# Two float32r passes on split operands for the sums, means and residuals of an encoder tower, with the norm's scale in the deviation's exponent

### What does this kernel compute?

```python
x = emb[tokens] * jnp.sqrt(jnp.float32(D_MODEL)) + pos_enc[None, :S, :]      # 128 sequences of 128 tokens, D 128
for i in range(LAYERS):                                                      # 4 layers
    q = jax.nn.elu((x @ Wq[i] + bq[i]).reshape(B, S, HEADS, -1)) + 1.0       # 8 heads of 16
    k = jax.nn.elu((x @ Wk[i] + bk[i]).reshape(B, S, HEADS, -1)) + 1.0
    v = (x @ Wv[i] + bv[i]).reshape(B, S, HEADS, -1)
    key_sum = jnp.sum(k, axis=-1, keepdims=True)
    weighted = jnp.sum(k * v, axis=-1, keepdims=True)
    ctx = q * weighted / (q * key_sum + EPS_ATTN)
    attn = ctx.reshape(B, S, D_MODEL) @ Wo[i] + bo[i]
    x = _layer_norm(x + attn, ln1_g[i], ln1_b[i])                            # (x - m) * rsqrt(v + eps) * g + b
    h = jax.nn.relu(x @ W1[i] + b1[i]) @ W2[i] + b2[i]                       # 128 -> 512 -> 128
    x = _layer_norm(x + h, ln2_g[i], ln2_b[i])
h = x
h = h + gated_linear_attention(_layernorm(h))   # 4 heads, 128 steps, group norm, gate
h = h + switch_ffn(_layernorm(h))               # 16 experts, one a token, capacity 1.2 N / 16
```

### Which lines change?

- The sums over a head, the means of the squares and of the head's output (576 products of 512 columns) become two float32r passes each: with the high half and with the low half of the moving operand. The constant matrices get float32r copies.
- The high halves are made by ScalarE: a second `Square` written as float32r, and a `Copy` of k and of k * v. The low halves are subtracted by VectorE (squares) and by GpSimd (k and k * v).
- The norm's gain g goes into the exponent of the deviation, exp(-0.5 ln(var + eps) + ln|g|), and only its sign is left in the weights. The residual matrices are then exact in float32r, and their third pass (256 in all) goes.
- The orders TURNS, CUT and BANK are other ones, GpSimd's among them. Some semaphores are merged, and some buffers of the FFN's chunks take the place of weights that are no longer needed after they are split.

```diff
 TURNS = {      # all four strings, CUT, BANK and BANK_X are replaced
...
+        a_hi = per_stream("a_hi", [P, TILE], F32R)
+        a_lo = per_stream("a_lo", [P, TILE], F32R)
+        kv_hi = per_stream("kv_hi", [P, TILE], F32R)
+        kv_lo = per_stream("kv_lo", [P, TILE], F32R)
...
+        kf_hi, kf_lo, sq_hi, sq_lo = a_hi, a_lo, a_hi, a_lo
...
             def sums(it, s, l):                                # TensorE
+                n = it * LAYERS + l + 1
                 b = psum.hold(pe, s, "ksum", l, it, s_tu[s], 2 * LAYERS, 2 * l + 1)
-                pe.wait_ge(s_elu[s], it * (2 * LAYERS) + 2 * l + 1)
-                pe.matmul(b[:], head_sum[:], kf[s][:], start=True, stop=True).then_inc(s_sum[s], 1)
+                pe.wait_ge(p_hi[s], split_no(it, "k", l))
+                pe.matmul(b[:], head_sum_r[:], kf_hi[s][:], start=True, stop=False)
+                yield
+                pe.wait_ge(p_lo[s], split_no(it, "k", l))
+                pe.matmul(b[:], head_sum_r[:], kf_lo[s][:], start=False, stop=True).then_inc(s_sum[s], 1)
                 yield
...                                                             # kv in the same way
             def mix(it, s, l):
-                product(z, "res1", l, x_hi[s], x_lo[s], start=True, stop=False)
+                part(z, "res1", l, 0, x_hi[s], start=True)
+                part(z, "res1", l, 0, x_lo[s])
...
             def var(it, s, n, name, l):
                 b = psum.hold(pe, s, name, l, it, s_rs[s], 2 * PER_Y, 2 * n + 1)
-                pe.wait_ge(s_sq[s], it * PER_Y + n + 1)
-                pe.matmul(b[:], mean_all[:], sq[s][:], start=True, stop=True).then_inc(s_var[s], 1)
+                pe.wait_ge(p_hi[s], split_no(it, "sq", n))
+                pe.matmul(b[:], mean_all_r[:], sq_hi[s][:], start=True, stop=False)
+                yield
+                pe.wait_ge(p_lo[s], split_no(it, "sq", n))
+                pe.matmul(b[:], mean_all_r[:], sq_lo[s][:], start=False, stop=True).then_inc(s_var[s], 1)
                 yield
...                                                             # down (res2) as mix, ovar (mean_v) as var
             def sums(it, s, l):                                # ScalarE
+                act.wait_ge(s_elu[s], it * (2 * LAYERS) + 2 * l + 1)
+                act.activation(kf_hi[s][:], kf[s][:], ACT.Copy).then_inc(p_hi[s], 1)
+                yield
+                act.wait_ge(s_kv[s], n)
+                act.activation(kv_hi[s][:], kv[s][:], ACT.Copy).then_inc(p_hi[s], 1)
+                yield
...
             def square(it, s, n, b, shift):
                 act.wait_ge(s_z[s], it * PER_Y + n + 1)
+                act.activation(sq_hi[s][:], b[:], ACT.Square, bias=shift).then_inc(p_hi[s], 1)
+                yield
                 act.activation(sq[s][:], b[:], ACT.Square, bias=shift).then_inc(s_sq[s], 1)
                 yield
...                                                             # outs (the head's output) in the same way
-            def deviation(it, s, n, b, eps):
+            def deviation(it, s, n, b, eps, log_gain=0.0):
...
-                act.activation(rs[s][:], rs[s][:], ACT.Exp, scale=-0.5).then_inc(s_rs[s], 1)
+                act.activation(rs[s][:], rs[s][:], ACT.Exp, scale=-0.5, bias=log_gain).then_inc(s_rs[s], 1)
...
             def gain(l):                                       # VectorE, once
                 if l:
-                    g = col(l - 1, "ln2_g")
+                    g = sign[:, 2 * l - 1:2 * l]
...
             def normed(it, s, n, b, shift, dst, hi=None, lo=None):
+                dve.wait_ge(p_hi[s], split_no(it, "sq", n))
+                dve.wait_ge(s_sq[s], it * PER_Y + n + 1)
+                dve.tensor_tensor(sq_lo[s][:], sq[s][:], sq_hi[s][:].bitcast(F32), ALU.subtract).then_inc(p_lo[s], 1)
+                yield
...                                                             # ovar in the same way
+            def sums(it, s, l):                                # GpSimd
+                pool.wait_ge(s_elu[s], it * (2 * LAYERS) + 2 * l + 1)
+                pool.wait_ge(p_hi[s], split_no(it, "k", l))
+                pool.tensor_tensor(kf_lo[s][:], kf[s][:], kf_hi[s][:].bitcast(F32), ALU.subtract) \
+                    .then_inc(p_lo[s], 1)
+                yield
+                pool.wait_ge(s_kv[s], it * LAYERS + l + 1)
+                pool.wait_ge(p_hi[s], split_no(it, "kv", l))
+                pool.tensor_tensor(kv_lo[s][:], kv[s][:], kv_hi[s][:].bitcast(F32), ALU.subtract) \
+                    .then_inc(p_lo[s], 1)
+                yield
+
             def stage(it, s, name):
+                if name[0] == "sums" and POOL_LOS:             # POOL_LOS = True
+                    yield from sums(it, s, name[1])
```

More of the change, by code:

```diff
@@ L50 @@
 XSLOTS = 8
+POOL_LOS = True
 FAR = 1.0e6
@@ L72 @@
     "pe": (
[L73 to L76, removed]
+        "aeeecaceaaacaaaeeeacaceeaecaaceecccxaaaaaeaaxaaeeeeceaaceeecceaecacxcceeaaececaaxaeeaaceaeeaaexeaeaa"
+        "aaaaaaceeaeeexbaeeeebbbeaeabbaaebababeaebabaaexbebeaaeebbbbbbbbaaabaaxaebabaaeeeaeaeeebbebbeaxababab"
+        "bebabaxaabbaababbbabbbebbdxaaabaabaaaadddbbaaddbbdaxdadbbabdbbdadbaxdbabaadddddddbbbbbddbbbbadadbaab"
+        "aaaaxdddaadbbdxdbdbdadbdbbbbddxbbddddbdaddddbbbbbddbbbb"),
     "act": (
-        "eeccacaeecccaaeeaceacaxeecaaaacccccecaeaaeeeeeaaceccxaaeaeaeacexaccaaeeacaecceacceabeebaeeaebebaaeeb"
-        "abebaeeaeebbeebbeeabaaxbbaabaabeeeaaxbbeabeabebaeababebabaeaeeabbbdxadaabbaaddbbaadbddabbaadxdddaaab"
-        "abaadbddbbddbbabaabddabdbxadadbabdbdadadbbbbaadb"),
+        "eecceecaeacaecaccaaececaaeeaaeecccxaacaaccccceaeaeaaeeeeeaxcceaaeecaceaaceaaeaaeexccaaceeaaaaeecceae"
+        "caceebbeabebaaeeeabbaeaebbaeaxbbeaaebbebeeebeaeabaabbaabaaeebbebeabxabbaeabbeaeabbeaabbbaaebbbxeaaaa"
+        "bebeaaddbadadbbaaabddaabbddabbddxbdbaaddaadbbabaadadbbbddbbaaddadabdxbddbabddbbadadbbdadbbadadaaddbb"
+        "bb"),
     "dve": (
[L82 to L85, removed]
+        "aaceaeeeaaaacaaeaecaaeecaexaaeaccceccecccxccccaxccaaeacceeeaaceeaaaeecacaeaexceaexaaeacccccccccccecc"
+        "eccccecaccccccccccbbbxabaaebbbbaaebaabaeabbaaexbaebbbaeeeeaeaeeeeeebxexeabbeebaaaebbbbbeaebababaaeea"
+        "baeeaeeebbebeeeeaexeeeexeaeaeeaeeeeeeebeddbdbdbadddbdbadbbdbadbdbaxbdxbadddabbbaaaaaaaaadaabaadadbdb"
+        "bxadxddddabadbdbdbbabadbbaaadadadaaabaaaaaaaaaabbbaaaaaaaaadxddd"),
     "pool": (
-        "axxcxcccxxxexxbaeaeaaed"),
+        "eaaexaaeaexccccbbaabxbbaaxxeeeeddbbxdddbbxaxaaa"),
 }
@@ L91 @@
     "pe": [None, ('var2', 3), ('qkv', 2)],
-    "act": [None, ('var2', 3), ('var2', 1)],
-    "dve": [None, ('var2', 3), ('up', 1)],
-    "pool": [None, 'outs', ('var2', 2)],
+    "act": [None, ('down', 3), ('var2', 1)],
+    "dve": [None, ('up', 3), ('qkv', 2)],
+    "pool": [None, 'decay', ('mix', 1)],
 }
@@ L103 @@
 BANK = [
-    "664232432402651521234321760061011617650457235567230322660157135320575",
-    "772473254627422610163701362513534232270664366624027057605731352307070",
-    "704606102362412741004104132015356240107234761535231514070351061542144",
+    "167110747175716515413316503105156176756514702173501505051375530735155",
+    "152432032061042576551063064371274006206272063063064072550642451020054",
+    "746244670602411406346374313231631231263473424747126737325437331436635",
 ]
-BANK_X = "1651443702504617"
+BANK_X = "3546251104132202"
 class Banks:
@@ L261, in build @@
         mean_v = sbuf("mean_v", [P, P])
+        head_sum_r = sbuf("head_sum_r", [P, P], F32R)
+        mean_all_r = sbuf("mean_all_r", [P, P], F32R)
+        mean_v_r = sbuf("mean_v_r", [P, P], F32R)
         causal = sbuf("causal", [P, P])
@@ L295, in build @@
         res2 = sbuf("res2", [P, LAYERS, D])
-        split_w = {n: [sbuf(f"{n}_{part}", [P, LAYERS, w], F32R) for part in ("hi", "lo")]
-                   for n, w in (("q", D), ("k", D), ("v", D), ("up", DFF), ("res1", D), ("res2", D))}
+        split_w = {n: [sbuf(f"{n}_{part}", [P, LAYERS, w], F32R) for part in parts_]
+                   for n, w, parts_ in (("q", D, ("hi", "lo")), ("k", D, ("hi", "lo")), ("v", D, ("hi", "lo")),
+                                        ("up", DFF, ("hi", "lo")), ("res1", D, ("hi",)), ("res2", D, ("hi",)))}
         res3 = sbuf("res3", [P, D])
+        gains = sbuf("gains", [P, 2 * LAYERS])
+        mag = sbuf("mag", [P, 2 * LAYERS])
+        sign = sbuf("sign", [P, 2 * LAYERS])
+        log_gain = sbuf("log_gain", [P, 2 * LAYERS])
         gqs = sbuf("gqs", [P, P])
@@ L389, in build @@
         const2 = sem("const2")
+        prep_mag = sem("prep_mag")
         prep_pe = sem("prep_pe")
@@ L399, in build @@
         rows_in = each("rows_in")
-        embT = each("embT")
+        turned = each("turned")
         x0 = each("x0")
@@ L407, in build @@
         s_sum = each("s_sum")
+        p_hi = each("p_hi")
+        p_lo = each("p_lo")
         s_tu = each("s_tu")
@@ L427, in build @@
         g_o = each("g_o")
-        g_h2 = each("g_h2")
```

(69 more changed lines are left out.)

52 lines of the change are left out of this document (31 added, 21 removed).

### What does the profiler show before the change?

How to read it: one execution, slowest core, us unless ns; L and a number is a source line. 1 busy time by engine, 2 the same in 40 slices (tenths; PEclk the granted TensorE clock), 3 DMA queues, 4 the chain that set the end, 5 groups by cost and what they waited for, 6 DMA issues and landing times.

```text
span 2675.3 us, 31690 instructions
## 1 busy us (share of the span) xinstructions
PE 2485.7 (93%) x9826; PEld 1540.9 (58%) x9826; DVE 1803.6 (67%) x4517; ACT 1583.0 (59%) x2677; POOL 454.3 (17%) x469
## 2 busy tenths in 40 slices
PE   4799999999999999999999999999999999999743
PEld 3455656566565666656556565666666666565432
DVE  4456667666676666766667766777777777686554
ACT  2466666666666666666666665666666666665410
POOL 2102000200200200020020021114112222211245
PEclk9899999999999999999999999999999999999856
DMA  9400000000000000000000002112101110211123
GB/s 201 70 0 17 9 9 2 19 9 10 20 8 9 15 6 6 4 15 6 9 15 6 9 12 59 37 52 49 37 27 39 33 30 21 50 34 30 30 62 102
DMA packets 116298, 78.72 MB, mean 29 GB/s; under 512 B 19156, under 2 KB 111194, under 8 KB 116133
## 3 DMA queue, kind: packets, MB, share of 16 engines
q1 hardware_dynamic: 95844, 56.58, 8.8%
q0 software_dynamic: 13952, 16.54, 3.4%
q10 hardware_dynamic: 6336, 3.58, 0.5%
HBM read 47.35 MB, written 41.62 MB: 33 GB/s over the span
## 4 chain that ended last, share of the span: by engine, by line
PE 89%; DVE 3%; issue 2%; ACT 2%; DMA 2%; SPq 2%; POOL 1%; ACTq 0%; POOLq 0%; DVEq 0%
PE bank L691 30%; PE bank L776 16%; PE bank L744 9%; PE bank L812 5%; PE bank L793 4%; PE bank L738 4%; PE bank L726 4%; PE bank L730 4%; PE bank L821 3%; PE bank L910 1%; PE bank L843 1%; PE bank L844 1%; PE bank L832 1%; PE bank L799 1%; PE bank L785 1%
## 5 line engine op out<-in xcount | busy, mean ns | idle before, releaser
L776 PE MATMUL bank<-hid,w2s 128*128 128x512 f32 x1024 | 486.1, 594 | 0.0
L957 ACT ACTIVATE hid<-bank,zb 128x512 f32<-128x512 f32 x512 | 338.5, 684 | 119.6 <-PE bank L691 115.6
L1691 POOL DMA_INDIRECT slot_rows<-row,slot x128 | 129.2, 1009 | 1404.2 <-DVE slot L1499 1221.7
L744 PE MATMUL bank<-sq,mean_all 128*128 128x512 f32 x576 | 302.2, 606 | 18.9 <-ACT sq L971 18.6
L1712 POOL DMA_INDIRECT out_rows<-yo,idp x160 | 164.4, 1028 | 679.4 <-DVE yo L1626 561.7
L976 ACT ACTIVATE rs<-bank,eps_tower 128x512 f32<-128x512 f32 x256 | 175.8, 687 | 167.3 <-PE bank L744 166.7
L776 PEld LDWEIGHTS bank<-hid,w2s 128*128 128x128 f32 x1024 | 191.7, 189 | 143.5 <-issue 110.1
L691 PE MATMUL bank<-x_hi,up_hi 128*128 128x512 f32 x512 | 258.1, 504 | 10.8 <-DVE x_hi L1302 9.9
L971 ACT ACTIVATE sq<-bank,zdown 128x512 f32<-128x512 f32 x128 | 88.0, 687 | 244.8 <-PE bank L776 239.7
L691 PE MATMUL bank<-x_hi,up_lo 128*128 128x512 f32 x512 | 217.4, 425 | 0.0
L691 PE MATMUL bank<-x_lo,up_hi 128*128 128x512 f32 x512 | 206.5, 403 | 0.0
(11 more groups left out here) (303 smaller groups left out, 5260.1 us busy)
## 6 DMA issues: line engine op xcount, KB each, us to landing
wb<-in_ewb SPq DMA_DIRECT2D x150, 128.0 KB
slot_rows<-void_row SPq DMA_DIRECT2D x16, 792.0 KB, 13.3
xin<-slot_rows SPq DMA_DIRECT2D x150, 66.0 KB
out_rows<-plain SPq DMA_DIRECT2D x32, 256.0 KB, 2.5
out_rows<-yo,idp POOLq DMA_INDIRECT x160
rows<-in_emb,idx POOLq DMA_INDIRECT x132, 3.4
slot_rows<-row,slot POOLq DMA_INDIRECT x128, 2.2
wb<-in_ewb ACTq DMA_DIRECT2D x10, 128.0 KB
```

What stands on the lines that cost most here:

```text
L744: pe.matmul(b[:], mean_all[:], sq[s][:], start=True, stop=True).then_inc(s_var[s], 1)
L776: mm = pe.matmul(z[:], w2s[:, l, j, :], hid[s][:, j, :], start=False, stop=j == FB - 1)
L957: act.activation(hid[s][:, j, :], bank(s, f"up{j}", l)[:], ACT.Relu, bias=zb1[:, l, j:j + 1]) \
L1691: pool.indirect_dma_start(slots_dram, bass.IndirectOffsetOnAxis(ap=slot[s][:, q:q + 1], axis=0), row[s][:, q, :], None, bounds_check=E * S ...
```

### How long did it take before?

| | |
|---|---|
| time, median of 3 runs | 2679.34 us (2676.1 to 2679.7) |
| the profiled execution's own time | 2677.35 us |
| its span in the trace | 2675.3 us |
| PE busy | 2485.7 us (93%), 9826 matmul instructions |
| VectorE busy | 1803.6 us (67%), 4517 instructions |
| ScalarE busy | 1583.0 us (59%), 2677 instructions |
| GpSimd busy | 454.3 us (17%), 469 instructions |
| chain that ended last | PE 89%, DVE 3%, issue 2%, ACT 2% |

### What happened to the run time?

The edit cost 2.9% of the run time.

The changed kernel takes 2757.52 us (median of 4 runs, 2750.17 to 2762.03) against 2678.44 us before: 1.029 times as long, 95% interval 1.027 to 1.032. It is 79 us slower where 214 us less were forecast.

What follows compares the result with a forecast made beforehand. TensorE was taken to bound the tower; 2000 us of its work in the stretch, 126 us of waits and 339 us outside gave 2465 us, range 2395 to 2570, against 2679 before.

Steps and rivals of the forecast that it cites:

- What TensorE saves: 576 products as two float32r passes each save 230 us, 256 residual passes that go save 59: together 289 us.
- That all of the saving lies on the path that sets the end: All 289 us saved on TensorE reach the end: 2390 us if the other engines keep pace.
- That the others have room: Between 60 and 2400 us ScalarE and VectorE take added steps, reaching 1871 and 1841 us beside TensorE's 2000.
- The sum: TensorE's 2000 us in the stretch, 126 of waits between engines and 339 outside the stretch make 2465 us.
- The added steps: ScalarE gets at most 396 us of squares and copies, VectorE 220 us of subtractions, GpSimd some 470 us.
- GpSimd late behind its transfers: GpSimd's subtractions come late behind indirect transfers or slow VectorE; TensorE idles 350 us, giving 2689 us; slower at 0.05.

### Why was the prediction wrong?

The prediction went: TensorE bounds the kernel; the shorter passes save 289 us of it; ScalarE, VectorE and GpSimd take up the added steps in the time they have free; TensorE's gaps grow from 51 to 126 us; so 2465 us. Measured were 2757.5 us against 2678.4.

The main cause: most of the time saved on TensorE does not reach the end, because TensorE then waits for steps of VectorE and ScalarE. TensorE's passes of the change, put into the old orders with no step added on any engine, saved 88 of 289 us: the round, the time from one tile's start to the next tile of the same stream, went from 224.1 to 215.5 us, not to 197. The gaps that TensorE's record shows in it grew from 2.3 to 12.4 us, and they end on VectorE or ScalarE. The new orders and the added steps then cost 167 us, which makes the kernel slower. Run by run, from 2678.8 us, the median of the kernel before beside the first of those runs (2678.4 to 2680.6 beside the others, so differences of 2 us say nothing):

| what is added, step by step | time, us | difference |
|---|---|---|
| kernel before | 2678.8 | |
| the shorter passes alone, old orders | 2590.7 | -88 |
| nearly the same in the new orders, at a lower granted clock | 2648.4 | +58 |
| ScalarE's copies of k and k * v | 2649.1 | +1 |
| the low halves of the sums and means: the whole change | 2757.5 | +108 |

Of the last 108 us, 28 are one stall at the start: with the wait for the slot rows moved behind GpSimd's first subtractions the kernel took 2729.5 us.

- *What TensorE saves.* The prices were right: a pass of 512 columns holds it for 0.23 us and a float32 product for 0.86, in the changed kernel as before. But its busy time fell by 140 us (2485.7 to 2345.8), not by 289. A pass's record lasts 0.40 us, though the next pass can start after 0.23, so a wait under 0.17 us counts as busy; and the granted clock fell from a mean of 0.973 to 0.941. With the shorter passes alone, at the full clock, the round's busy time fell by 18.7 of the 27 us.
- *That all of the saving lies on the path that sets the end.* This step failed: with the shorter passes alone 88 of 289 us arrived. A TensorE that counts as busy for 99% of a round sets most of the pace now; that doesn't tell how far below it the next limit lies. Here that limit was near: cutting only the residual's passes, 59 us, saved 30. No busy share showed it; with the shorter passes alone VectorE was 70% busy and ScalarE 68%. Counted by starts (129 float32 products at 0.86 us, 324 passes at 0.23, some 31 us of smaller products, an estimate), TensorE was held for some 216 of the 224 us before; with the shorter passes alone (75 products, 408 passes) it is some 189 of 215.5. So its waits went from some 8 to some 26 us a round, most of what did not arrive.
- *That the others have room.* Failed in the same way: room on average is not room when it's needed. In the changed kernel VectorE is 77% busy in a round, but one stretch of 14.2 us has it busy for 14.0 with TensorE idle for 3.1, and another of 26 us has TensorE 99% busy and VectorE at 68%. In the chain that ended last TensorE's share went from 89% to 58%, VectorE's from 3% to 21%, ScalarE's from 2% to 8%.
- *The sum.* It was 2000 us of TensorE's busy time, 126 of its gaps and 339 outside the stretch from 60 to 2400 us. The same work in the changed kernel, in a stretch from 60 to 2480 us, took 2151 + 269, and 340 outside it. So two terms were mis-sized: the gaps by 143 us, and the busy time by 151.
- *The added steps.* Their durations were near the forecast or under it (VectorE's subtraction 701 ns for 686, GpSimd's 1.4 us for 1.8). Their effect isn't told by their length: ScalarE's 256 copies cost nothing in a kernel without low halves, while the low halves cost 80 us beyond the stall at the start.
- *GpSimd late behind its transfers*, the way named for a slower kernel. The form was wrong: without GpSimd's subtractions the kernel still took 2698.9 us and its steady rounds 225 to 229 us, as with them. What the subtractions did was the start (GpSimd's wait for a fill by DMA held TensorE up for 32.5 us) and part of the last rounds.
- *The new orders* were not in the sum at all. With nearly the same steps they take 222.0 us a round against 215.5 for the old ones, at a granted clock of 0.97 against 1.00; the clock's share in that is not separated.

The Trainium skill (Perfetto Trace Analysis, Identifying the Most-Contended Engine) says to optimize the engine with the highest occupancy first, and not to judge TensorE's headroom by its matmul busy share. The runs agree with the first only as far as the next limit, 88 of 289 us, and with the second: behind a busy share of 99% lay some 8 us of waits in a round of 224, by the estimate above. The same page (Optimization Strategy) says that the most contended engine can change over time and that such stretches may be interleaved; the two stretches of 14.2 and 26 us show such a change within one round.

One tile's own chain does not set the round: a single stream alone went from tile to tile in 144 us before and in 160 to 164 us with the change. That leaves the steps of different tiles, which wait for each other in the fixed orders of the engines; this is argued from what the other runs exclude. Whether some other order of the three tiles brings the round under 215 us stays open; none was tried.

### What carries over to other kernels?

Before work is moved off an engine that is 99% busy, ask what the round costs without it: run the kernel with that engine's work cut and nothing added, though the output then lacks a part. Here that run alone would have shown that, in the orders at hand, 88 us of 289 were to be had, to be set against every added step. Read the other engines' room in the stretch where their result is waited for, not from their average, and look at what an engine's program waits for before giving it a new step early in the kernel.

### What did the runs show of the hardware?

Steps of VectorE that have all their operands in SBUF, and none in a bank of PSUM, can be held up beside GpSimd's subtractions. One with a single operand and one with two, in the changed kernel:

```profile
L1343 DVE TENSOR_SCALAR hid<-hid 128x512 f32<-128x512 f32 x128 | 77.8, 608 | 0.0
...
L1469 DVE TENSOR_TENSOR cx<-hid,x 128x512 f32<-128x512 f32 x32 | 38.1, 1190 | 0.0
```

and the same two without GpSimd's subtractions:

```profile
L1348 DVE TENSOR_SCALAR hid<-hid 128x512 f32<-128x512 f32 x128 | 55.3, 432 | 0.0
...
L1474 DVE TENSOR_TENSOR cx<-hid,x 128x512 f32<-128x512 f32 x32 | 21.8, 682 | 0.0
```

608 against 432 ns and 1190 against 682 ns on average: 39 us of VectorE's busy time in these two groups. The average of the first comes from a few long ones (least, median and longest, ns):

```profile
L1343 DVE TENSOR_SCALAR hid<-hid x128: 410/418/2967, 62.0 to 2578.4; 128x512 f32<-128x512 f32 x128
```

In the trace 64 of the 128 lie beside a subtraction of GpSimd; they take 798 ns on average, and the other 64 take 417. Steps that read one operand from a bank of PSUM are not slower there: of L1347's 128 the 100 beside a subtraction take 741 ns, the others 745. The Trainium skill (SBUF — State Buffer, Who interferes with whom) says that VectorE and GpSimd share a pair of ports that one instruction locks until it's done; the rows agree. That did not set the steady rounds, which took 225 to 229 us with GpSimd's subtractions and without.

The granted clock differed between orders of the same passes. With the shorter passes alone it was 1.00 in a round of the old orders, with TensorE busy for 203.06 of 215.5 us, and 0.97 in a round of the new ones, with 204.99 of 222.0 us; there TensorE went back and forth between 2.4 and 1.2 GHz. In that round, after a wait of 1.31 us, passes started 0.42 us apart, and later 0.23 again:

```profile
702.07 1.48 PE L833 MATMUL bank<-x,res 128*128 128x512 f32 x2 [1.31 <-DVE x L1377]
...
704.21 0.63 PE L772 MATMUL bank<-kv_hi,head_sum_r 128*128 128x512 f32 x1
704.63 0.63 PE L766 MATMUL bank<-a_hi,head_sum_r 128*128 128x512 f32 x1
...
706.23 0.40 PE L789 MATMUL bank<-a_hi,mean_all_r 128*128 128x512 f32 x1
706.46 0.40 PE L730 MATMUL bank<-x_hi,res_hi 128*128 128x512 f32 x1
```

Rounds of one kernel, with the same steps in the same orders, also differ with the clock. In the changed kernel without the low half of the squares:

```profile
293.05:515.83 222.78, 203.10 (x841) 130.66 (x840) 157.18 (x352) 159.77 (x270) 58.06 (x48) 0.98 0.05 11
515.83:742.72 226.89, 207.85 (x842) 133.03 (x840) 158.61 (x352) 159.62 (x270) 57.30 (x48) 0.96 0.05 11
```

That is 4.1 us for 0.02. By this measure, an estimate, the clock could make most of the 6.5 us between the old and the new orders. Whether the clock lengthens the round or the waits lower the clock, the runs don't tell apart.
